# An extra product of 256 columns ahead of each wait for one-hots in the placing stage of a two-layer graph network

**Trace summary.** How to read it: one execution, slowest core, us unless ns; L and a number is a source line. 1 busy time by engine, 2 the same in 40 slices (tenths; PEclk the granted TensorE clock), 3 DMA queues, 4 the chain that set the end, 5 groups by cost and what they waited for, 6 DMA issues and landing times.

```text
span 1719.3 us, 48428 instructions
## 1 busy us (share of the span) xinstructions
PE 1578.1 (92%) x11098; PEld 1303.1 (76%) x11098; DVE 1530.9 (89%) x7638; ACT 1170.5 (68%) x3562; POOL 1238.7 (72%) x1432
## 2 busy tenths in 40 slices
PE   2659999869999999999999969999999999999996
PEld 1545555558999899998999858888888888888884
DVE  8879999869888888888888859999999999999997
ACT  1426767525666666666666648888888888888887
POOL 5008999966777777777777557888888888888873
PEclk8559999989999999999999979999999999999998
DMA  1000000047887888887888644444444444444442
GB/s 46 1 1 1 0 0 0 1 108 179 205 203 200 200 206 206 204 204 196 206 205 206 160 111 126 129 133 129 129 129 128 128 129 129 129 129 129 128 130 71
DMA packets 368589, 217.20 MB, mean 126 GB/s; under 512 B 31345, under 2 KB 348384, under 8 KB 368554
## 3 DMA queue, kind: packets, MB, share of 16 engines
q1 hardware_dynamic: 340967, 190.69, 43.7%
q0 software_dynamic: 26656, 25.81, 6.0%
q10 hardware_dynamic: 931, 0.30, 0.1%
HBM read 158.32 MB, written 77.27 MB: 137 GB/s over the span
## 4 chain that ended last, share of the span: by engine, by line
PE 48%; DVE 20%; POOL 12%; issue 10%; ACT 6%; DVEq 2%; DMA 1%; ACTq 0%; POOLq 0%; SPq 0%
PE psum L1645 9%; PE psum L1661 7%; DVE nat_area L1279 7%; POOL src_oh L665 6%; ACT sort_area L1978 5%; PE psum L1620 5%; PE psum L1732 4%; PE psum L1627 4%; POOL dinv L671 4%; PE psum L1633 3%; PE psum L1636 3%; DVE sort_area L1290 3%; PE psum L1725 3%; PE psum L1718 3%; DVE stats L1317 2%
## 5 line engine op out<-in xcount | busy, mean ns | idle before, releaser
L720 POOL DMA_INDIRECT gx<-h_scratch,gidx x392 | 438.6, 1119 | 118.4 <-issue 97.2
L720 POOL DMA_INDIRECT gx<-in_x,gidx x294 | 325.7, 1108 | 91.0 <-issue 58.6
L1967 ACT ACTIVATE sort_area<-psum,gates 128x128 f32<-128x128 f32 x1176 | 314.7, 400 | 3.2
L1279 DVE SCALAR_TENSOR_TENSOR nat_area<-psum,vec 128x128 f16<-128x128 f32 x1176 | 255.5, 285 | 0.3 <-PE psum L1732 0.3
L1645 PE MATMUL psum<-wz,xT 128*128 128x256 f32 x784 | 190.3, 386 | 3.9 <-DVE res L1147 2.1
L665 POOL TENSOR_SCALAR src_oh<-iota,sort_s 128x128 f16<-128x128 f32 x200 | 122.1, 618 | 99.4 <-ACT sort_s L1848 99.4
L1745 PE MATMUL psum<-sort_area,ident 128*128 128x512 f32 x392 | 186.5, 599 | 6.6 <-ACT sort_area L1967 6.6
L1881 ACT ACTIVATE p<-psum,rc 128x128 f32<-128x128 f32 x392 | 112.1, 369 | 92.7 <-PE psum L1661 92.7
L1661 PEld LDWEIGHTS psum<-s1T,oh 128*128 128x128 f32 (+1 forms) x1176 | 147.0, 192 | 25.1 <-issue 0.6
L1645 PEld LDWEIGHTS psum<-wz,xT 128*128 128x128 f32 x784 | 141.6, 191 | 19.9 <-issue 4.5
L1718 PE MATMUL psum<-oh,gx 128*128 128x128 f32 x784 | 152.7, 277 | 3.6 <-DMA gx<-h_scratch,gidx 3.6
(11 more groups left out here) (381 smaller groups left out, 4232.0 us busy)
## 6 DMA issues: line engine op xcount, KB each, us to landing
h_scratch<-h2g SPq DMA_DIRECT2D x97, 258.0 KB, 4.2
xg<-in_x SPq DMA_DIRECT2D x97, 256.0 KB
xT<-in_xT SPq DMA_DIRECT2D x97, 256.0 KB
h_scratch<-h1g SPq DMA_DIRECT2D x97, 256.0 KB, 3.6
h1g<-h_scratch SPq DMA_DIRECT2D x97, 256.0 KB
out<-sort_area SPq DMA_DIRECT2D x97, 256.0 KB, 2.2
h2g<-h_scratch SPq DMA_DIRECT2D x49, 258.0 KB
sort_area<-h_scratch SPq DMA_DIRECT2D x48, 258.0 KB
```

The costliest lines, as they stand in the source:

```text
L720: nc.gpsimd.indirect_dma_start(out=gx[0:rows, s, t, :], out_offset=None, in_=table, in_offset=bass.IndirectOffsetOnAxis(ap=gidx[0:rows, s, ...
L1279: last = v.scalar_tensor_tensor(dot_junk[:, k, t, :], bank(2 + 3 * s + k)[:, t * P:(t + 1) * P], 0.0, vec[:, k * D:(k + 1) * D], ALU.max, ...
L1967: last = a.activation(ay[:, k, t, :], bank(2 + 3 * s + k)[:, t * P:(t + 1) * P], ACT.Relu, scale=gates[:, k, t:t + 1])
```

**Old kernel.**

| | before |
|---|---|
| median of 3 runs | 1722.49 us |
| profiled execution: its own time | 1721.08 us |
| its span | 1719.3 us |
| mean granted TensorE clock | 0.952 of full speed |
| PE busy | 1578.1 us (92%) |
| DVE busy | 1530.9 us (89%) |
| placing stage, first one-hots to last one-hots | 38.8 to 107.2 us |

**Computes.**

```python
# x: 50000 x 128 f32; src, dst: 75000 edges, sorted by dst, 50000 of them self loops
edge_index = jnp.stack([src, dst])
x = _layernorm(x + _L0_gnn_ref(x, edge_index, ...))   # |h[dst] - h[src]| messages, segment sum, count, linear
x = _layernorm(x + _L1_gnn_ref(x, edge_index, ...))   # degree-normed aggregation, three gated branches
return x
```

**Change tried.** In each half step TensorE gets one more product in front of its wait for the one-hots. It multiplies `all16` with the first 256 columns of `iota_t` and writes columns 128 to 383 of the PSUM bank of the step; the placed fields use columns 0 to 79 of the same bank. Nothing reads what it writes. There are 148 half steps.

```diff
                 o = bank(s)[:, 0:NF * CP].rearrange("p (f c) -> p f c", f=NF)
                 for h in range(2):
+                    mm(bank(s)[:, P:3 * P], all16[:], iota_t[:, 0:2 * P], start=True, stop=True)
                     pe.wait_ge(place, 2 * i + (h + 1))
                     for c in range(CB):
                         last = mm(o[:, :, h * CB + c], place_oh[:, 2 * s + h, :, c], step_v[:, s, h * CB + c, :], start=True, stop=True)
```

**After the run.** Change in run time: +0.20%.

| | before | after |
|---|---|---|
| median of 20 runs | 1726.97 us (1721.49 to 1732.01) | 1729.86 us (1726.23 to 1732.00) |
| ratio after / before | | 1.0020, 95% interval 1.0011 to 1.0029 |
| profiled execution, its own time | 1721.08 us | 1731.42 us |
| its span | 1719.3 us | 1729.7 us |
| mean granted TensorE clock | 0.952 | 0.961 |

The change makes the kernel slower, by 0.2%: the ratio of 1.0020 stands for about 3.5 us, and the medians lie 2.9 us apart. The spans of the two profiled executions lie 10.4 us apart, more than the medians do, because the one of before is one of that kernel's fastest runs (5.9 us under its median) and the one of after lies 1.6 us above its own median.

What follows compares the result with a forecast made beforehand. VectorE was taken to set the placing stage's pace. Low-clock rounds at the start cost +1.2 us and five folds gain 1.5 us each, -7.5 us; net about -6 us gives 1716.5 us, range 1712 to 1727 us.

Steps and rivals of the forecast that it cites:

- the pace of before: Placing stage: VectorE needs 1.34 us per four half steps, TensorE's products 0.72 us; VectorE loses time only at four folds.
- about four rounds until the clock rises: Start of the placing stage: gapless TensorE at about 1.6 us a round soon lifts the clock, costing +1.2 us.
- I expect it to stay: Placing rounds after the rise: the high clock holds, as a stretch with PE 56% busy had kept it.
- VectorE sets the pace again: Placing rounds at 2.4 GHz: TensorE needs at most 1.2 us, under VectorE's 1.34 us, so nothing is gained there.
- The gain at a fold: Five folds: transposes 0.6 us and fold products about 1.1 us shorter, less 0.1 us; 1.5 us each, -7.5 us.
- The way to the other side: Placing stage: clock stays at 1.2 GHz, 37 rounds each 0.26 us longer, about 1732 us; slower by over 0.2%: chance 0.15.
- let gain and loss cancel: Placing stage: if the clock alternates between its levels, gain and loss cancel and the kernel takes near 1722 us.
- have their clock as before: Stages after the placing stage: their TensorE clock is unchanged, so no gain or loss was counted there.

Runs made afterwards that it cites:

- the stage entered at 2.4 GHz: The changed kernel plus 56 unread products of 392 columns in TensorE's idle time ahead of the placing stage: 1728.41 us, ratio to before 1.0022 (0.9995 to 1.0049).

**Why the prediction was wrong.**

The forecast was 1716.5 us, 6 us faster than the 1722.49 us of the first three runs of before. Twenty runs of before have a median of 1726.97 us, and the changed kernel measured 1729.86 us, 0.2% or about 3.5 us slower. So 4.5 us of the miss is the starting point and the rest is the change.

**The main cause.** At 1.2 GHz TensorE, and no longer VectorE, sets the pace. The placed products of a half step take it 0.18 us (sixteen in 0.72 us), and with an extra product of 256 columns a half step takes 0.34 to 0.37 us. A round of four half steps and one gap then takes 1.57 us where VectorE needs 1.34, and the clock stayed at 1.2 GHz for some 53 of the stage's 79 us. In the trace the placing stage grew by 4.5 us. That it is the columns is shown by size: with 16 columns the stage took 74.6 us (74.4 before) and the time was that of before (0.9997, 0.9980 to 1.0014); with 128 columns it took 76.7 us, with 256 columns 78.9 us. With 384 columns a low round was longer still (1.78 us), but the clock rose 5 us into the stage, and the stage took 78.0 us.

**What held VectorE up.** The prediction read the pace of before rightly: VectorE's one-hots, 1.34 us a round, and waits only at the folds. With 16 extra columns, and so with nothing but the extra instruction, round and fold stayed as they were.

**The step that failed: "about four rounds until the clock rises", and "I expect it to stay".** The prediction set down 1.2 us for four low rounds and counted the rest of the stage at the high clock. It took a stretch in which PE reads as fully busy for one in which the clock is high. From 40 to 52 us PE was busy for 11.83 of 12.00 us, and the clock was 0.50; it rose for the first time 38 us into the stage, fell after 3 us, and rose again at 95 us. The busy share is a poor guide to how densely short products follow each other: an extra product of 16 columns reads as 0.17 us busy, though the placed one behind it starts 0.02 us after it (45.25 and 45.27 us). The length mattered in these traces: with 384 columns the clock was up 5 us into the stage, with 16 columns never in it. What exactly raises the clock stays open; the kernel with no extra product in its rounds, but with 56 products ahead of the stage, also had the clock up twice for 3 to 4 us. The Trainium skill, "TensorE: Matmul & The Clock Gate", section "A second HAM failure mode: psum-queue depth-cycling", tells of a kernel whose engine idles for moments between groups of products and whose clock goes to and fro between the levels; this trace agrees, with a gap of about 0.2 us in each round and the clock up at 78, down at 81 and up at 95 us. The same page, section "Wait — 56ns, not 53.3ns?", gives a distance of 107 ns for each 128 columns at the low clock; the trace agrees, as the placed products start 0.17 us behind an extra product of 256 columns and 0.27 to 0.28 us behind one of 384.

**"VectorE sets the pace again" at 2.4 GHz: missed by a little.** The round there is 1.39 us and not 1.34. With the stage entered at 2.4 GHz, the first block, all at the high clock, took 11.07 us against 10.75 before. The prediction had 1.2 us for TensorE from 0.72 us of bare products; the gap at the top of each round, 0.3 us at the high clock, was not in it.

**The gain at a fold: about right in size, rare in fact.** The forecast was 1.5 us at each of five folds, 7.5 us in all (its terms, 0.6 + 1.1 - 0.1, add up to 1.6). At the high clock a fold took 4.78 us against 6.09, a gain of 1.31 us. Only the fourth and the fifth fold had it. At the low clock a fold became 0.86 us longer (6.95 us), since extra products stand ahead of the placed ones that VectorE waits for: its waits rose from 1.5 to 2.1 us for the transposes and from 1.5 to 1.76 us behind the fold. The sum had no term for that.

**The way to the other side** was named: the clock stays at 1.2 GHz, each round is 0.26 us longer, about 1732 us, which is 9.6 us over its starting point. The mechanism and its price (0.23 us a round) are what happened, for two thirds of the stage. The clock did alternate, a case for which the prediction let gain and loss cancel; they did not, as the first four blocks cost 1.4 to 2.2 us each and the short fifth block and the last fold gave back 1.1 and 1.3.

**The later stages "have their clock as before": not quite.** Entering at another moment, the changed kernel made the products between the last fold and the sort stage at the low clock, and lost 1 us more there. The sort stage took 201.4 us in the trace of after and 197.2 in that of before, but 202.5 us with 16 extra columns, where the placing stage was unchanged. It runs in one of two beats (183 or 178 products of TensorE in 30 us, both at the high clock), and a run can change from one to the other on the way. This makes the total a blunt measure of the stage: with 384 columns the stage was 3.6 us longer in its trace and the kernel's median not above before's (ratio 0.9988, 0.9973 to 1.0003). The stage itself also differs from run to run, since the changed kernel's twenty runs have mean granted clocks of 0.956 to 0.965, and only one of them was traced. So how much of the measured 3.5 us is the placing stage's 5.6 us up to the sort, and how much is the mixture of beats in the 20 runs, stays open; that the stage itself is slower is shown by its trace. The fastest of the twenty runs of each kernel lie 4.7 us apart (1721.49 and 1726.23 us).

**What bounds the round with the extra product** is settled only in part. It lengthens with the columns. With all extra products in a bank of their own and the first of each step ahead of its waits, it stayed at 1.59 us. What the once-a-round gap waits for is open.

**What to carry to other kernels.**

Work that nobody reads, put into an engine's idle time to raise its clock, is paid for at the low clock first; work out the round with that price, and count the gaps between groups, before counting the gain. A PE row that reads as nearly full did not tell the clock here, where the products are short: read the granted clock of the same stretch. Where a later stage can run in two beats, judge a change in an earlier one by the length of its own stage in several traces, since the total moves by more than the change does.

**What the runs showed of the hardware.**

In the changed kernel TensorE stood at 1.2 GHz for the first 38 us of the stage, with PE reading as 98% busy between the folds, in products of 256 columns with groups of four short ones between; with 384 columns in the same places it was at 2.4 GHz after 5 us. The high clock was often lost in folds of 5 to 7 us, in which TensorE waits 0.7 us ahead of the transposes and 1.0 us behind them, but not in all: the changed kernel went through the fourth fold at 1.00 (103 to 108 us) and, with the stage entered at 2.4 GHz, lost the clock in the first (0.50 from 52 to 57 us). It was also lost between folds, at about 81 us in the changed kernel.
